# Two-layer decoder on one core: attention 1 and experts 1 written as one program, with another order of the experts' preparation

### What does this kernel compute?

```python
x = layernorm(x + L0_ffn(x))                 # "c": results of experts 0, gathered and normalised
x = layernorm(x + L1_attn(x))                # "l": 4 heads of 64, full 128x128 softmax, q/k/v/o with biases
x = layernorm(x + L1_xattn(x, ctx, ctx))     # "r": x * (1 + decayed running sum of ctx*ctx)
h = rmsnorm(x) * rms_w
logits = h @ router_w                        # 8 experts, the best 2 weighted by a softmax of the two
w_dense = the two weights of each token, spread over 8 columns
moe = sum_e w_dense[:, e] * ((silu(h @ w_gate[e]) * (h @ w_up[e])) @ w_down[e])   # 128 wide
shared = (silu(h @ sw_gate) * (h @ sw_up)) @ sw_down
out = layernorm(x + moe + shared)
```

### Which lines change?

Attention 1 and experts 1 become one program with no barrier between them and no hardware loops.

- From the third pair on, each step of attention 1 also scales (VectorE), turns (TensorE) and copies (ScalarE) the tokens of an earlier pair for the experts, takes its router scores, rounds it (ScalarE) and splits off the rest (GpSimd). The mean squares are no longer taken by statistics of their own: the inverse root for the RMS norm is worked out from the variance of normalisation "r".
- Expert weights are loaded one expert at a time from the start of the program, rounded on ScalarE and split on GpSimd, one expert per step.
- Normalisation "c" is on ScalarE; the copy of the pair to `x_cur` on ScalarE is gone.
- Tokens are routed in two halves: the first between the last two steps of attention, the second among the experts' items of groups 1 and 2 (an item is one expert of one group).
- 3.5 of the 4 sets of up products of the first two items are issued within the last step of attention or right behind it; the last two pairs are turned among the items.
- Spreading products are issued ahead of the up products and left out for the shared expert. The items of all groups form one pipeline; the sum and normalisation of a group run beside the items of the next.

```diff
+                def step(u):                      # TensorE, one pair of attention 1
+                    t, a, h = u + 2, u + 1, u - 2
+                    if 0 <= u <= LAST:
+                        need(pe, qk_copied, u, 6)
...
+                            mm.then_inc(scores.sem, 1)
+                    if 0 <= h:
+                        turn_h(h)
+                    if 0 <= t <= LAST:
+                        need(pe, done["c"], t, 2)
+                        need(pe, turn_copied, t - 1, 1)
+                        need(pe, ht_copied, h, 2)
...
+                        mm.then_inc(turned.sem, 1)
...
+                    if u == LAST:
+                        need(pe, v_added, LAST, 1)
+                        raise_(0, 0)
+                        raise_(0, 1)
+                    elif 0 <= h:
+                        need(pe, turn_copied, min(t, LAST), 1)
+                        router_scores(h)
...
+                        if u == LAST:
+                            raise_(1, 0)
...
+                for u in range(-2, NPAIR):
+                    step(u)
+                raise_(1, 1)
+                router_scores(LAST - 2)
+                pe.wait_ge(select_loaded, 16)
+                turn_comb(0)
+                turn_h(LAST - 1)
+                for i in range(ITEMS):
+                    if i == 1:
+                        router_scores(LAST - 1)
+                    if i == 8:
+                        turn_h(LAST)
+                    if i == 9:
+                        router_scores(LAST)
+                    if i == 0:
+                        pe.wait_ge(comb_copied, 1)
+                    if i == 17:
+                        need(pe, gate_used, weighted_items(i - 1) - 1, 1)
+                        turn_comb(1)
+                    if i == 18:
+                        pe.wait_ge(comb_copied, 2)
+                    if i + 1 < ITEMS and i not in (1, 9):
+                        expand(i + 1)
+                    if i + 2 < ITEMS:
+                        raise_(i + 2, 0)
+                        raise_(i + 2, 1)
...
+                    lower(i)
...
+                def turn_h(h):
+                    need(pe, h_scaled, h, 2)
+                    need(pe, logits_copied, h - 1, 1)
+                    for kc in range(KC):
                         for j in range(2):
+                            mm = pe.transpose(psum[:, T, kc * PAIR + j * P:kc * PAIR + (j + 1) * P], h_tok[:, j, kc * P:(kc + 1) * P],
+                                              ident[:])
+                    mm.then_inc(h_turned.sem, 1)
...
+                def copy_h(h):                    # ScalarE
+                    need(act, h_turned, h, 1)
+                    need(act, ht_split, h - 2, 1)
+                    need(act, router_done, h - 2, 1)
+                    for kc in range(KC):
+                        nc.scalar.activation(ht[:, h % 2, kc], psum[:, T, kc * PAIR:(kc + 1) * PAIR], ACT.Copy,
+                                             scale=rms_w[:, kc:kc + 1]).then_inc(ht_copied.sem, 1)
...
+                    if 0 <= g <= LAST:
+                        need(act, rooted["c"], g, 4)
+                        for j in range(2):
+                            nc.scalar.activation(x_res[:, 2 * g + j], y_c[:, j], ACT.Identity, scale=rstd["c"][:, 0, j:j + 1],
+                                                 bias=shift_c[:, j:j + 1]).then_inc(done["c"].sem, 1)
+                    if 0 <= c < TILES1:
+                        need(act, w_loaded[c % 2], c // 2, 3 * 16)
+                        nc.scalar.copy(w_parts[:, 0, :, :, c * P:(c + 1) * P], w_in[:, c % 2]).then_inc(w_rounded.sem, 1)
+                        nc.scalar.copy(down_parts[:, 0, c], down_in[:, c % 2]).then_inc(w_rounded.sem, 1)
...
+                def scale_h(d):                   # VectorE
+                    normalise("r", d, y_r)
+                    need(dve, h_turned, d - 1, 1)
+                    for j in range(2):
+                        vec.tensor_scalar(h_tok[:, j], y_r[:, j], mean_var["r"][:, j, 0:1], rstd["r"][:, 1, j:j + 1],
+                                          ALU.subtract, ALU.mult).then_inc(h_scaled.sem, 1)
...
+                    if u == LAST - 1:
+                        choose_first(0)
+                        choose_second(0)
...
+                def split_w(c):                   # GpSimd
+                    need(pool, w_rounded, c, 1)
+                    nc.gpsimd.tensor_tensor(w_parts[:, 1, :, :, c * P:(c + 1) * P], w_in[:, c % 2],
+                                            w_parts[:, 0, :, :, c * P:(c + 1) * P], ALU.subtract).then_inc(w_split.sem, 1)
+                    need(pool, w_rounded, c, 2)
+                    nc.gpsimd.tensor_tensor(down_parts[:, 1, c], down_in[:, c % 2], down_parts[:, 0, c], ALU.subtract) \
+                        .then_inc(w_split.sem, 1)
```

More of the change, by code:

```diff
@@ L184, in program @@
         rows_out = nc.dram_tensor("expert_results", [MAX_TILES0 * P, D], F32).ap()
[L185 to L193, removed]
+        idx = sb("idx", [P, 2, NB + 2], mybir.dt.int32)
+        top = sb("top", [P, 4, NB])
+        by_token = sb("by_token", [P, NB, 2, D])
+        experts_0(nc, signals, ins, sb, need_alone, psum, x_res, ident, gate, rank_e, before, table, idx, top, by_token[:, :, 0],
+                  rows_out, by_token[:, :, 1])
+        attention_experts_1(nc, signals, ins, out, sb, need_alone, psum, x_res, ident, identb, half, idx, top, by_token, rows_out,
+                            router, rms_w, rank_e[:, E0 - E1:])
 def self_attention_0(nc, signals, ins, sb_, need_alone, psum, x_res, ident, identb, half, w_qk, w_v, w_o,
@@ L1651, in _, with attention_experts_1 @@
                 steps(dve, step)
-def self_attention_1(nc, signals, ins, sb_, need_alone, psum, x_res, ident, half, idx, top, x_sh, rows_out, sums):
+def attention_experts_1(nc, signals, ins, out, sb_, need_alone, psum, x_res, ident, identb, half, idx, top0, by_token, rows_out,
+                        router, rms_w, rank_e):
     with ExitStack() as ctx:
@@ L1715, in self_attention_1 @@
[L1715 to L1724, removed]
@@ L1725, in self_attention_1 @@
-        gathered = [Signal(ctx.enter_context(nc.semaphore(f"a2_gathered{s}")), 0, 4 * 16) for s in range(2)]
-        T, Q, K, V, S, O = 0, 1, 2, 3, (4, 5), (6, 7)
[L1729 to L1738, removed]
+        var_eps = {n: sb("var_eps_" + n, [P, 2, 2]) for n in norms}
@@ new lines, in attention_experts_1 @@
+        moments = {n: signals.named("moments_" + n, 2, NPAIR) for n in norms}
+        rooted = {n: signals.named("rooted_" + n, {"c": 4, "r": 3, "l": 2}[n], NPAIR) for n in norms}
+        done = {n: signals.named("done_" + n, 2, NPAIR) for n in norms}
+        weighed = signals.named("weighed", 4, NPAIR)
+        gained = signals.named("gained", 2, NPAIR)
+        idx_copied = signals.named("idx_copied", 1, NPAIR)
+        gathered = [Signal(semaphore(f"gathered{s}"), 0, 4 * 16) for s in range(2)]
@@ new lines, in attention_experts_1 @@
+        h_scaled = signals.named("h_scaled", 2, NPAIR)
+        h_turned = signals.named("h_turned", 1, NPAIR)
+        ht_copied = signals.named("ht_copied", 2, NPAIR)
+        ht_rounded = signals.named("ht_rounded", 1, NPAIR)
+        ht_split = signals.named("ht_split", 1, NPAIR)
+        router_done = signals.named("router_done", 1, NPAIR)
+        logits_copied = signals.named("logits_copied", 1, NPAIR)
+        w_loaded = [Signal(semaphore(f"w_loaded{s}"), 0, 3 * 16) for s in range(2)]
+        w_rounded = signals.named("w_rounded", 2, TILES1)
@@ L1740, in self_attention_1, with expert, weighted_items @@
+        finished = signals.named("done", 4, NG)
+        stored = [Signal(semaphore(f"stored{s}"), 0, 32) for s in range(2)]
+        T, Q, K, V, S, O = 0, 1, 2, 3, (4, 5), (6, 7)
+        GATE, UP, EXPAND = (1, 2), (3, 4), (0, 5)
+        LAST = NPAIR - 1
+        def expert(i):
+            return i % TILES1
+        def weighted_items(i):
+            return i - i // TILES1
         with nc.Block() as block:
@@ L1749, in _ @@
+                for g in range(NG):
+                    for k in range(2):
+                        need(sp, finished, g, 2 * k + 2)
+                        sp.dma_start(out[4 * g + 2 * k:4 * g + 2 * k + 2].rearrange("b s d -> s b d"), y_out[:, g % 2 * 2 + k]) \
+                            .then_inc(stored[g % 2].sem, 16)
+                for s in range(2):
+                    sp.wait_ge(stored[s].sem, 64)
             @block.tensor
             def _(pe):
-                for free in (p_turned, weighted, projected):
-                    free.open(pe)
@@ new lines, in router_scores, with turn_comb @@
+                def router_scores(h):
+                    need(pe, ht_copied, h, 2)
+                    for j in range(2):
+                        for kc in range(KC):
+                            mm = pe.matmul(psum[:, T, j * E1:(j + 1) * E1], ht[:, h % 2, kc, j * P:(j + 1) * P], router[:, kc],
```

(141 more changed lines are left out.)

849 lines of the change are left out of this document (362 added, 487 removed).

### What did one profiled run look like?

How to read it: one execution, slowest core, us unless ns; L and a number is a source line. 1 busy time by engine, 2 the same in 40 slices (tenths; PEclk the granted TensorE clock), 3 DMA queues, 4 the chain that set the end, 5 groups by cost and what they waited for, 6 DMA issues and landing times. The chain is left out here.

```text
span 1092.3 us, 19820 instructions
## 1 busy us (share of the span) xinstructions
PE 840.6 (77%) x6534; PEld 571.3 (52%) x6567; DVE 644.7 (59%) x1349; ACT 431.0 (39%) x991; POOL 407.5 (37%) x650
## 2 busy tenths in 40 slices
PE   3699888788787888885366999729778275999996
PEld 2466666433232333322143888627667263877875
DVE  6467775477887778783562111046777595455454
ACT  1133332227665656664212344316545152222221
POOL 5755461365665656533056000073543372000000
PEclk8799999869898979887778899959889656999998
DMA  3945532223222322212963334330101120000000
GB/s 101 211 102 105 162 72 53 55 69 84 71 75 69 81 65 71 56 27 67 378 210 124 98 115 126 95 118 20 39 20 20 53 84 0 1 20 20 0 19 19
DMA packets 86338, 86.72 MB, mean 79 GB/s; under 512 B 8329, under 2 KB 81505, under 8 KB 85553
## 3 DMA queue, kind: packets, MB, share of 16 engines
q1 hardware_dynamic: 82993, 76.77, 25.2%
q0 software_dynamic: 3264, 8.92, 2.8%
HBM read 40.51 MB, written 19.40 MB: 55 GB/s over the span
## 5 line engine op out<-in xcount | busy, mean ns | idle before, releaser
L1087 DVE TENSOR_REDUCE a_neg_max<-psum 128x2 f32<-128x512 f32 x256 | 167.1, 677 | 39.4 <-PE psum L976 38.4
L1039 ACT ACTIVATE stack<-psum 128x512 f32<-128x512 f32 x256 | 146.5, 596 | 76.1 <-PE psum L986 74.9
L976 PE MATMUL psum<-stack 64*128 64x256 bf16 x512 | 102.5, 303 | 19.8 <-DVE a_neg_max L1087 18.9
L2238 PE MATMUL psum<-m_ht_parts,m_w_parts 128*128 x432 | 108.1, 402 | 1.7 <-ACTq L112 1.7
L986 PE MATMUL psum<-stack 64*128 64x256 bf16 x512 | 100.9, 293 | 5.6 <-DMA stack<-a_max_rows 5.1
L950 PE MATMUL psum<-stack,a_v_pad 128*32 128x256 f32 x1024 | 90.3, 428 | 4.6 <-ACT stack L1039 1.8
L2238 PEld LDWEIGHTS psum<-m_ht_parts,m_w_parts 128*128 128x128 f32 x432 | 81.2, 193 | 17.6 <-issue 2.0
L976 PEld LDWEIGHTS psum<-stack 64*128 64x128 bf16 x512 | 33.8, 99 | 97.8 <-DVE a_neg_max L1087 71.8
L581 DVE TENSOR_REDUCE neg_max<-psum 128x4 f32<-128x512 f32 x64 | 43.7, 686 | 51.4 <-PE psum L447 51.4
L1621 DVE COPY m_r_t<-psum 128x512 f32<-128x512 f32 x24 | 15.6, 686 | 86.1 <-PE psum L1532 86.1
L2332 POOL TENSOR_SCALAR m_mean_sq<-m_mean_var 128x4 f32<-128x4 f32 x4 | 0.8, 198 | 174.5 <-DVE m_mean_var L2320 174.5
(11 more groups left out here) (293 smaller groups left out, 1939.3 us busy)
## 6 DMA issues: line engine op xcount, KB each, us to landing
stack<-parts SPq DMA_DIRECT2D x48, 256.0 KB, 5.1
stack<-parts SPq DMA_DIRECT2D x96, 128.0 KB, 2.6
expert_rows<-m_zeros SPq DMA_DIRECT2D x1, 6144.0 KB, 25.5
m_r_tok<-expert_rows SPq DMA_DIRECT2D x12, 512.0 KB, 4.3
expert_results<-m_y_tok SPq DMA_DIRECT2D x12, 512.0 KB, 3.2
stack<-mask_scratch SPq DMA_DIRECT2D x32, 128.0 KB, 2.7
m_w<-in_l0m_w SPq DMA_DIRECT2D x1, 4096.0 KB, 22.4
m_w<-in_l0m_w SPq DMA_DIRECT2D x1, 2816.0 KB, 12.0
```

Source lines behind the costliest of these rows:

```text
L976: mm = pe.matmul(psum[:, B[n % 2], qc * T1:(qc + 1) * T1], head[:, 0, qc * P:(qc + 1) * P], head[:, 1], start=True, stop=True)
L1039: nc.scalar.activation(probs[:, (n ^ 1) % 8], psum[:, C[n % 2]], ACT.Exp).then_inc(exps.sem, 1)
L1087: nc.vector.tensor_reduce(neg_max[:, j, :, n % 2, n % 8 // 2], psum[:, B[n % 2]].rearrange("p (c t) -> p c t", t=T1), AX.X, ALU.max, negat ...
L2238: mm = pe.matmul(psum[:, 2 * n + t % 2], w_parts[:, wp, n, kc, t * P:(t + 1) * P], ht_parts[:, hp, kc, tokens], start=(kc, wp, hp) == prod ...
```

### What were the times without the change?

| | us |
|---|---|
| median of 3 runs (lowest to highest) | 1091.12 (1085.24 to 1091.21) |
| the profiled execution, its own time / span | 1094.09 / 1092.3 |
| TensorE matmul busy | 840.6 (77%) |
| VectorE busy | 644.7 (59%) |
| ScalarE busy | 431.0 (39%) |
| GpSimd busy | 407.5 (37%) |

### Did it help?

Change in run time: -3.3%.

The changed kernel takes 1054.8 us (median of 4, 1049.74 to 1058.0) against 1088.19 us of the kernel before on the same chip; the ratio is 0.9669, 95% interval 0.9631 to 0.9707. The forecast was 1059 us. The profiled execution took 1052.26 us, its span is 1050.5 us: 41.8 us under the profiled one of before. The medians are 33.4 us apart, so differences of single stages are good to a few us.

The account below looks back on a forecast made before the run. It took the items as bound by TensorE and the stage before them by chains through VectorE, ScalarE and GpSimd. Sum: 1091.1 - 54.3 + 20 + 12 - 4 - 5 - 1 = 1059 us, range 1042 to 1078.

Parts of the forecast that it names:

- the 54.3 us from 862.3 us to the first up product: Between attention 1 and the experts' items: preparation and routing (30.7 + 23.6 us) are removed whole, and come back in part.
- another 4 us off for up products issued early: First two items: three of four sets of up products are issued in attention, 4 us off.
- 17 us for the token part: Attention 1: six steps gain transposes, router products, a PSUM exchange and ScalarE work, 17 us added.
- 3 us for routing the first half: Attention 1: routing the first half of the tokens adds 3 us.
- the 2.8 us a step: Attention 1: added cost of each of six steps, with extra products filling part of TensorE's wait for probabilities.
- The case that the prediction named for the other side: Attention 1 bound by in-order exchange, 10 us more a step, and routed halves stall items: about 1105 us; slower 0.07.
- 8 for turning the last pairs and the routing weights: Among the items: turning the last two pairs and the routing weights, with router products, costs TensorE 8 us.
- 4 for waits around the second routing: Among the items: waits around the second routing cost 4 us.
- -5 us for the seams between groups: Items: nine take 39.2 us while groups repeat every 40.9, so three seams save 5 us.
- -1 us for spreading products left out: Items: leaving out four spreading products saves 1 us.

### Why was the prediction right, and where one term had the wrong cause?

**The main cause.** The kernel became faster because the stretch between attention 1 and the first down product, in which nothing of the items ran but 12 us of up products at its end, shrank from 69.9 us to 7.9 us, while attention 1 paid 19.2 us and the items 5.2 us for the work taken over. Of the 62 us, 42 stay gone when the token part of the preparation (scaling, turning, router scores, splits, the first routing) is put back behind attention (28.0 us are then left there): that version took 1065.7 us, 10.9 us more than the changed kernel and 24.6 us less than the kernel before. Moving the token part into attention is worth the rest, 20.1 us off the stretch for 8.7 us on attention.

**The stretch that goes.** The prediction removed the 54.3 us from 862.3 us to the first up product. This was right, and short by 3.6 us, since attention's last projection ended at 858.7 us: its windows were cut by eye at the end of the last pair's normalisations. It took another 4 us off for up products issued early. The up products ahead of the first down product took 12.0 us before, and the whole stretch takes 7.9 us now, 4.1 less; but that is 18 products in place of 36, the slow first twelve among those that went, plus turning, router products and waits, so this agreement is in part luck. All 24 up products of the first two items are out of the way by then, 18 in attention's last step and six right behind it. Also right was that the stretch would not come back whole. The waiting was serial chains at a low clock (14.35 us to the first scaled tokens, 20.8 us of turning, 18.9 us of routing, TensorE's mean granted clock 0.56 in the stretch), and most of that had no need to be serial.

**Attention 1.** The prediction added 17 us for the token part (transposes, router products, copies through one PSUM bank, more ScalarE work) and 3 us for routing the first half, 20 in all. The trace shows 19.2 us, but this is the step that failed in its cause, and that the sum fits is luck: no term in it was for GpSimd holding up VectorE. With only the weight splits of GpSimd left out, attention took 128.4 us instead of 138.5, and the kernel 1046.1 instead of 1054.8; VectorE's product with the running sums went from 1039 to 422 ns. With only the token part and the first routing taken out of attention, it took 129.8 us, against 119.4 before. So about half of the growth is GpSimd's subtractions for the weights, about half the token part with the routing and its own subtractions; the 2.8 us a step that the prediction put on TensorE and ScalarE were too much, and the missing term made up for it. VectorE's account says the same: in attention it was busy for 84.5 us before and 105.3 after, 20.7 more, and its idle time hardly moved (34.8 and 33.3 us). 11.4 of the 20.7 us are two groups of 16 instructions that meet GpSimd's work, the product just named and the scaling ahead of it (18.2 us together before, 29.6 after). The rows that would have given the term were in the trace of the kernel before: two-input routing operations of 4.81, 2.31 and 4.69 us beside GpSimd's subtractions, and 0.29 us without.

The case that the prediction named for the other side, ten us more for each step of attention and about 1105 us, did not come: the growth is 3.2 us for each of the six steps that took work over.

The section "Who interferes with whom" of the page "SBUF — State Buffer" of the Trainium skill says that a VectorE instruction with two SBUF inputs contends with a GpSimd instruction that reads SBUF, and that the port pair the two engines share is an exclusive lock. The traces agree: each of the three long routing operations ends within 0.2 us of the end of a GpSimd subtraction, and a reduction with one input takes 0.29 us beside the same subtractions.

**The items.** Beside the early up products, which lie ahead of the first down product in both traces and so belong to the stretch above, the prediction was +12 us (8 for turning the last pairs and the routing weights, 4 for waits around the second routing), -5 us for the seams between groups, -1 us for spreading products left out. That is +6, and +5.2 was measured, again in part by luck. Turning and router products were too dear at 8 us: their records are 3.1 us among the items and 2.2 us just ahead of them. The second routing cost nothing: TensorE did not wait once between 935 and 1038 us. The seams' waits of 4.2 us before are gone. But 5.3 us of waits that had no term came in their place: 1.38 and 2.58 us at the down products of the two items whose spreading product had been put behind the up products, and 1.38 us at the last item. The granted clock dipped behind the second (a mean of 0.83 from 925 to 935 us).

**The end.** It is 2.1 us shorter; the last sums and normalisation now go in two halves, and the prediction had no term for it. Of the 4.2 us between the forecast of 1059 us and the 1054.8 us measured, 2.9 us are that the sum started from 1091.1 us, while the kernel before has a median of 1088.2 over four runs.

**What the parts named in the change are worth.** Putting normalisation c back on VectorE took 1057.0 us, a difference from 1054.8 that the intervals don't separate: VectorE waits 10.5 us more for GpSimd's root of c and 12.1 us less for its root of l and for ScalarE's exponentials. The order of the spreading product is worth much, but only against the wrong alternative: issued one item ahead and behind the up products, the kernel took 1107.7 us (two runs, 1103.8 and 1111.6), with TensorE waiting 47.9 us in 32 places, since VectorE splits one item only after it has weighted the next. It brings no gain over the kernel before, which issued it two items ahead and waited 4.2 us in all.

**What stays open.** How the 42 us that need no token work inside attention divide between the weights' removal, the missing barrier and mean squares, and routing in halves was not measured one by one. Only one share is known, in the kernel before: leaving out the weight splits made it 10.8 us faster. Which of GpSimd's operations holds the one-input scaling was not tested by a run of its own.

### What carries over to other kernels?

Look for the stretch where the engine that bounds the next stage mostly waits, and list which chain fills it; work that needs only weights goes out first, and routing can run beside products that don't need it. When work moves into a busy stage, price not only its own time on its engine but whom it blocks: here GpSimd's subtractions had a VectorE instruction on the critical chain take 1039 ns instead of 422, which shows as busy time of VectorE and in no wait. And when a helper product is issued ahead for another engine, follow that engine's program order to see how many items ahead it has to be.

### What did the runs show of the hardware?

- A VectorE instruction of two SBUF inputs that met a GpSimd subtraction lasted until that subtraction ended: 4.81 us for one of 0.29 us. It went the other way round too: a GpSimd subtraction of 128x2304 that began 2.5 us before the end of VectorE's own of that size took 7.34 us, the next one of that size 5.08 us.
- With GpSimd's work in short pieces (1.25 to 1.41 us for the weights' 128x512, 0.77 us for 128x256) the longest product with the running sums took 1.51 us, but four pieces back to back brought the mean to 1039 ns, against 422 without the weights' pieces.
- One SBUF tensor as input did not always spare VectorE: scalings of 128x256 took 890 ns in the mean where they started together with GpSimd's pieces, and 407 ns in normalisation "r". A reduction of 0.29 us was not held.
- A wait of 2.58 us amid the items came with a dip of the granted clock: in the ten us around it the mean was 0.83, the twelve down products behind the wait took 2.54 us against 1.57 before it, and the next twelve up products 3.81 us instead of 3.09. The wait of 1.38 us at 890 us left the mean of its ten us at 1.00.
